# Post-norm decoder layer on eight cores: the first half of the self-attention queries in two pieces, the keys between them

## The chip, the cores and the metric

The kernel runs on the 8 cores of one Trainium2 chip. Each core takes one batch element and does the whole layer for it; the cores do not talk to each other. The metric is the device time of the slowest core, in microseconds (us). A profiled execution lists all instructions of every core with start and duration, counted from the core's own first instruction.

## The reference

Cut to what is computed, for one batch element x of 128 x 512 and a context of 128 x 512:

```
def attn(x):                                  # 32 query heads, 8 key heads, head width 16, causal
    q, k, v = x @ Wq, x @ Wk, x @ Wv
    q, k = rope(q), rope(k)                   # x1*cos - x2*sin, x1*sin + x2*cos
    return softmax(mask(q k^T / 4)) v @ Wo
x = layernorm(x + attn(x))
x = layernorm(x + cross_attention(x, concat(ctx, x)))     # 32 heads of 128, 4 key heads
x = layernorm(x + base(x) + 2 * top-2-of-8 LoRA experts(x))
```

All of it is float32. The change touches only `attn`, up to the softmax of the first 16 heads.

## The kernel before

Every engine has its program written out by hand, in order, with semaphores between them. An engine that waits holds up all that stands behind it in its own program.

Self-attention takes the 32 query heads in two halves of 16. A half is projected (`project_q`, 4 chunks of the contraction, 256 columns), rotated on VectorE (`rope_q`, with `rotate`, three products and a sum), transposed on TensorE (`transpose_q`) and copied with its scale into `qt` (`queries_scaled`, the first half on ScalarE, the second on VectorE). The keys are projected in one go (`project_k`), rotated in two halves (`rope_k`), each written twice with zeros between into `kpad`, transposed (`transpose_k`) and copied by ScalarE into `kt` (`keys_in_blocks`).

The scores come in eight waves of four heads. Wave w stands in the PSUM bank `SC[w % 4]`; a mask is written there first (`masked`), and the scores are added by matmuls on 32 rows of the array each (`scores`): a `half` has four such row groups (slots), and two matmuls on each. VectorE takes the negated maximum of each wave, ScalarE the exponentials (`exponentials(g)`), TensorE the transposes of the probabilities (`transpose_probs`), and then the values are weighed (`weigh_values`) and projected out (`project_out`).

What sets the order around the change:

- TensorE: warm-up matmuls on constants, three masks, `add_x` (x added into the output bank), then `project_q(0)`, `project_k`, and the rest as the function at the end of its block says. `transpose_probs(0)` stands behind `project_v`.
- ScalarE: `queries_scaled(0)`, `keys_in_blocks()` for both halves, then `exponentials(0)`, `exponentials(1)`, `probs_copy(0)` and so on.
- VectorE: `rope_q(0)`, `rope_k(0)`, `rope_k(1)`, two maxima, `rope_q(1)`, `values_in_blocks`, maximum 2, `queries_scaled(1)`.
- SyncE (SP) issues the loads: `xt`, the first half of the query weights in two transfers of two chunks, the K weights; then, each behind a wait, the second half's two transfers, the V weights (behind the landing of the K weights), the context and the weights of what follows.
- GpSimd makes the constants, then waits for the context (L352) and splits it and 72 weight pieces into a high and a low part (L363). Cross-attention uses these on TensorE (L402), three passes for each product.

The profile counts one fp32 matmul as two records, so a `scores` block of eight matmuls is sixteen records.

Of the kernel before, what the change touches and what calls it, by code (L numbers as in the profile page):

```python
# [17 lines left out]
F32 = mybir.dt.float32  # L18
# [3 lines left out]
ALU = mybir.AluOpType  # L22
# [4 lines left out]
P = 128  # L27
B, T, D = 8, 128, 512
C = D // P
# [52 lines left out]
def decoder(nc, x, xt_in, context, sa_wq, sa_wkv, sa_wo, stream, lora, base_b, table, out):  # L82
    with ExitStack() as ctx:
# [45 lines left out]
        qrot = sbuf("qrot", [P, 2, D // 2], F32, sa)  # L129
        kpad = sbuf("kpad", [P, 2, 2, NS // 2, 2, HD], F32, sa)  # L130
# [55 lines left out]
        xt_landed, k_ready, v_ready, q_ready = (sem(n) for n in ("xt_landed", "k_ready", "v_ready", "q_ready"))  # L186
        roped_k, roped_q, v_copied = sem("roped_k"), sem("roped_q"), sem("v_copied")
# [27 lines left out]
        QB, KEYB, VALB, QTB, KTB = bank[0:2], bank[6], bank[0], (bank[5], bank[1]), (bank[0], bank[6])  # L215
# [3 lines left out]
        WARM_START, WARM_NORM = 6, 6  # L219
# [65 lines left out]
        @block.sync  # L285
        def _(sp):
            def query_weights(a, half):
                chunks = slice(half * C // 2, (half + 1) * C // 2)
                sp.dma_start(wq[:, a, chunks, :], sa_wq[a, :, chunks, :]).then_inc(wq_in[2 * a + half], 16)  # L289
# [36 lines left out]
            sp.dma_start(out[:, HALVES[0]], y[:, HALVES[0]]).then_inc(stored, 16)  # L326
            sp.wait_ge(stored, 32)

        @block.gpsimd
        def _(pool):  # L330
# [16 lines left out]
            pool.memset(eps[:], EPS).then_inc(made, 1)  # L347
            pool.tensor_copy(identr[:], ident[:]).then_inc(identr_set, 1)
# [41 lines left out]
        def _(pe):  # L390
# [29 lines left out]
            def project_q(a, chunks):  # L420
                for c in chunks:
                    if c % (C // 2) == 0:
                        pe.wait_ge(wq_in[2 * a + c // (C // 2)], 16)
                    mm = pe.matmul(QB[a][:, 0:D // 2], xt[:, c, :], wq[:, a, c, :],
                                   start=(c == 0), stop=(c == C - 1), skip_group_check=True)
                    if c == C - 1:
                        mm.then_inc(q_ready, 1)
# [23 lines left out]
            def transpose_k(half):  # L451
                pe.wait_ge(roped_k, half + 1)
                transpose_blocks(KTB[half], [kpad[:, half, e].rearrange("p r e d -> p (r e d)") for e in range(2)])\
                    .then_inc(kt_ready, 1)

            def transpose_q(half):

                pe.wait_ge(roped_q, half + 1)
                transpose_blocks(QTB[half], [qrot[:, half, j * P:(j + 1) * P] for j in range(2)]).then_inc(qt_ready, 1)

            def masked(waves):

                for w in waves:
                    if w >= NS // 2:
                        pe.wait_ge(exp_done, w - NS // 2 + 1)
                    elif w == NS // 2 - 1:

                        pe.wait_ge(qt_copied, 1)
                    pe.matmul(SC[w % (NS // 2)][:], identb[:], maskb[:].unsqueeze(1).to_broadcast([P, GS, T]),  # L469
                              start=True, stop=False, skip_group_check=True)  # L470

            def scores(half, slots):


                pe.wait_ge(kt_copied, half + 1)
                pe.wait_ge(qt_copied, half + 1)
# [29 lines left out]
            def weigh_values(c):  # L506
# [3 lines left out]
                if c == 0:  # L510

                    pe.wait_ge(qt_copied, 2)
# [170 lines left out]
            project_v()  # L683
            transpose_probs(0)
            transpose_q(1)
# [89 lines left out]
        def _(act):  # L775
# [41 lines left out]
            def keys_in_blocks():  # L817

                for half in range(2):
                    act.wait_ge(kt_ready, half + 1)  # L820
                    copy(kt[:, half, :], KTB[half][:, 0:2 * T]).then_inc(kt_copied, 1)

            def queries_scaled(half):

                act.wait_ge(qt_ready, half + 1)
                copy(qt[:, 2 * half:2 * half + 2, :], QTB[half][:, 0:2 * T].rearrange("p (c n) -> p c n", c=2), HD ** -0.5)\
                    .then_inc(qt_copied, 1)
# [69 lines left out]
            queries_scaled(0)  # L897
            keys_in_blocks()
# [79 lines left out]
        def _(dve):  # L978
# [11 lines left out]
            def rotate(src, heads, part, beside):  # L990

                v, r1 = (t.rearrange("p (h d) -> p h d", h=heads) for t in (src, beside))
                r2 = rot2[:, part, 0:heads, :]
                cos = consts[:, C_COS:C_COS + HD].unsqueeze(1).to_broadcast([P, heads, HD])
                nsin = consts[:, C_NSIN:C_NSIN + HALF].unsqueeze(1).to_broadcast([P, heads, HALF])
                sin = consts[:, C_SIN:C_SIN + HALF].unsqueeze(1).to_broadcast([P, heads, HALF])
                dve.tensor_tensor(r1, v, cos, ALU.mult)
                dve.tensor_tensor(r2[:, :, 0:HALF], v[:, :, HALF:], nsin, ALU.mult)
                link(dve.tensor_tensor(r2[:, :, HALF:], v[:, :, 0:HALF], sin, ALU.mult))
                return r1, r2  # L1000

            def rope_k(half):

                r1, r2 = rotate(KEYB[:, half * KD // 2:(half + 1) * KD // 2], KV // 2, 2 + half, KEYB[:, 2 * KD + half * KD // 2:2 * KD + (half + 1) * KD // 2])
                for e in range(2):
                    last = dve.tensor_tensor(kpad[:, half, e, :, e, :], r1, r2, ALU.add)
                last.then_inc(roped_k, 1)

            def rope_q(half):

                dve.wait_ge(q_ready, half + 1)
                r1, r2 = (r.rearrange("p (r j e) d -> p r j (e d)", r=NS // 2, j=2)
                          for r in rotate(QB[half][:, 0:D // 2], H // 2, half, QB[half][:, D // 2:D]))
                dve.tensor_tensor(qrot[:, half].rearrange("p (j r n) -> p r j n", j=2, r=NS // 2), r1, r2, ALU.add)\
# [8 lines left out]
            def queries_scaled(half):  # L1023

                dve.wait_ge(qt_ready, half + 1)
                dve.tensor_scalar(qt[:, 2 * half:2 * half + 2, :], QTB[half][:, 0:2 * T].rearrange("p (c n) -> p c n", c=2),
# [131 lines left out]
            dve.wait_ge(made, 6)  # L1158
            dve.wait_ge(consts_in, 16)
# [130 lines left out]
```

## Time and profile before

| | us |
|---|---|
| median of 3 runs (lowest to highest) | 137.53 (137.14 to 138.15) |
| the profiled execution's own time | 138.34 |
| its span on the slowest core (core 1) | 136.5 |
| TensorE busy | 127.4 |
| GpSimd busy | 106.3 |
| ScalarE busy | 95.3 |
| VectorE busy | 86.4 |

The page shows the slowest core, core 1; the timelines below say which core they are of. The span runs from a core's first instruction to its last; the 1.8 us between span and time lie around it. PE is TensorE, ACT ScalarE, DVE VectorE, POOL GpSimd, SP SyncE, and a q behind the name is the engine's own sequencer.

### The profile page before, as it was taken

How to read it: one execution, taken by the hardware profiler on the slowest of the kernel's cores; microseconds unless marked ns; L12 is line 12 of the kernel's file. 1: busy time of each engine (PE TensorE's matmuls, PEld its weight loads, DVE VectorE, ACT ScalarE, POOL GpSimd, SP SyncE). 2: the span in 40 equal slices, each digit the busy share in tenths (PEclk: the TensorE clock that was granted, in tenths of full speed). 3: DMA queues.
4: the chain of work that ended last, by engine and by line, in shares of the span. 5: the costliest groups of instructions: out<-in, count | busy, mean ns of one | idle time of the engine just before them, and what ended most of it. 6: DMA issues, size and time to landing. Idle time of an engine off the chain costs nothing.

```text
span 136.5 us, 2509 instructions; the slowest of 8 cores (134.3 to 136.5 us)
## 1 busy us (share of the span) xinstructions
PE 127.4 (93%) x846; PEld 103.9 (76%) x846; DVE 86.4 (63%) x209; ACT 95.3 (70%) x232; POOL 106.3 (78%) x109
## 2 busy tenths in 40 slices
PE   7789699999999999999999999999999999999940
PEld 1576576576888889898899899988999888875820
DVE  0044698675522466877867777787887987637752
ACT  4002697895798899999788886999986544505271
POOL 7000299989999999999999999999999999940000
PEclk9999999999999999999999999999999999999996
DMA  3758999997864853854754664674675000000002
GB/s 98 195 175 182 270 332 239 383 324 271 221 202 204 302 154 163 307 166 156 293 187 158 274 194 158 269 216 144 254 283 185 6 0 0 0 5 0 0 0 77
DMA packets 5682, 24.06 MB, mean 176 GB/s; under 512 B 675, under 2 KB 1955, under 8 KB 3366
## 3 DMA queue, kind: packets, MB, share of 16 engines
q1 hardware_dynamic: 5382, 23.75, 52.6%
q10 hardware_dynamic: 288, 0.15, 0.4%
q8 instruction: 7, 0.11, 0.3%
q14 instruction: 5, 0.04, 0.1%
HBM read 23.64 MB, written 0.26 MB: 175 GB/s over the span
## 4 chain that ended last, share of the span: by engine, by line
PE 82%; DMA 10%; DVE 4%; SPq 1%; issue 1%; ACT 1%; DVEq 0%; ACTq 0%
PE bank L402 58%; PE bank L393 12%; DMA wkv<-in_wkv 10%; PE bank L502 3%; PE bank L760 3%; PE bank L529 2%; PE bank L480 2%; DVE stats L1057 1%; PE bank L753 1%; PE bank L441 1%; DVE share_of L1048 1%; PE bank L766 1%; PE bank L469 1%; SPq L289 1%; DVE pt L1034 1%
## 5 line engine op out<-in xcount | busy, mean ns | idle before, releaser
L363 POOL TENSOR_TENSOR wl<-raw,wh 128x512 fp32r<-128x512 f32 x72 | 90.2, 1327 | 1.0 <-ACT wh L779 0.5
L779 ACT ACTIVATE wh<-raw 128x512 fp32r<-128x512 f32 x66 | 36.5, 630 | 0.5 <-PE bank L402 0.5
L779 ACT ACTIVATE xpth<-bank 128x512 fp32r<-128x512 f32 x16 | 9.6, 598 | 11.5 <-PE bank L393 11.5
L402 PE MATMUL bank<-wh,xtl 128*128 128x512 f32 x40 | 17.1, 426 | 0.0
L402 PE MATMUL bank<-wl,xth 128*128 128x512 f32 x40 | 15.7, 394 | 0.0
L402 PE MATMUL bank<-wh,xth 128*128 128x512 f32 x40 | 15.7, 393 | 0.0
L1140 DVE TENSOR_SCALAR xp<-bank,xsum 128x256 f32<-128x256 f32 x32 | 14.0, 480 | 0.6
L867 ACT ACTIVATE bank<-bank,xmax 128x256 f32<-128x256 f32 x32 | 14.3, 449 | 0.0
L1131 DVE TENSOR_REDUCE xmax<-bank 128x2 f32<-128x512 f32 x16 | 11.0, 686 | 3.7 <-PE bank L402 3.7
L988 DVE TENSOR_TENSOR xptl<-bank,xpth 128x512 fp32r<-128x512 f32 x16 | 11.0, 688 | 3.2 <-ACT xpth L779 3.1
L402 PE MATMUL bank<-wl,xoh 128*128 128x512 f32 x32 | 12.8, 401 | 0.0
L402 PE MATMUL bank<-wh,xoh 128*128 128x512 f32 x32 | 12.5, 390 | 0.0
L1152 DVE CAST xoh<-bank 128x256 fp32r<-128x256 f32 x16 | 6.8, 424 | 7.4 <-PE bank L402 7.2
L402 PE MATMUL bank<-wh,xol 128*128 128x512 f32 x32 | 10.7, 390 | 0.0
L352 POOL CAST cxh<-cx_raw 128x512 fp32r<-128x512 f32 x1 | 0.6, 614 | 12.5 <-DMA cx_raw<-in_context 12.5
L393 PE MATMUL bank<-ident,xp 128*128 128x128 f32 x64 | 9.7, 274 | 0.0
L402 PE MATMUL bank<-kh,xql 128*128 128x256 f32 x32 | 9.5, 297 | 0.0
L402 PE MATMUL bank<-kh,xqh 128*128 128x256 f32 x32 | 9.1, 284 | 0.0
L402 PE MATMUL bank<-kl,xqh 128*128 128x256 f32 x32 | 9.0, 283 | 0.0
L813 ACT ACTIVATE probs<-bank,smax 128x128 f32<-128x128 f32 x32 | 8.9, 377 | 0.1
L402 PEld LDWEIGHTS bank<-wh,xth 128*128 128x128 f32 x40 | 7.5, 188 | 1.8
L882 ACT ACT_TABLE_LOAD x6 | 7.7, 1283 | 1.3 <-PEq L1283 1.2
(160 smaller groups left out, 286.1 us busy)
## 6 DMA issues: line engine op xcount, KB each, us to landing
raw<-in_stream SPq DMA_DIRECT2D x17, 1024.0 KB, 6.0
raw<-in_stream SPq DMA_DIRECT2D x4, 512.0 KB, 11.7
wq<-in_wq SPq DMA_DIRECT2D x4, 256.0 KB, 4.4
wo<-in_wo SPq DMA_DIRECT2D x1, 1024.0 KB, 11.6
raw<-in_lora SPq DMA_DIRECT2D x1, 528.0 KB, 4.0
wkv<-in_wkv SPq DMA_DIRECT2D x2, 256.0 KB, 6.6
xt<-in_xt SPq DMA_DIRECT2D x1, 256.0 KB, 3.1
cx_raw<-in_context SPq DMA_DIRECT2D x1, 256.0 KB, 7.4
```

What stands on the lines that cost most here:

```text
L363: pool.tensor_tensor(piece(wl, n, j), piece(raw, n, j), piece(wh, n, j).bitcast(F32), ALU.subtract).then_inc(w_split, 1)
L393: last = pe.transpose(dst[:, j * P:(j + 1) * P], s, ident[:])
L402: mm = pe.matmul(o, l, r, start=(first and i == 0), stop=(last and i == len(ops) - 1), skip_group_check=True)
L502: mm = pe.matmul(o[quad * QUAD:(quad + 1) * QUAD, 0:T], stationary(w, (1 - e) * HD), pt[:, w % 4, i, :], start=(e == 0), stop=(e == 1), sk ...
L779: return act.activation(o, i, ACT.Copy, scale=scale)
L813: last = act.activation(probs[:, g % 2, i, :], SC[g % len(SC)][:, i * T:(i + 1) * T], ACT.Exp, bias=smax[:, g % len(SC), i:i + 1])
L867: last = act.activation(s, s, ACT.Exp, bias=xmax[:, u % 2, j:j + 1], accum_out=xsum[:, u % 2, 0, j:j + 1])
L882: act.activation(unread[:, i:i + 1], eps[:], function)
L988: return dve.tensor_tensor(o, whole, high.bitcast(F32), ALU.subtract)
L1131: dve.tensor_reduce(xmax[:, u % 2, :], XS[u % 2][:, :].rearrange("p (j k) -> p j k", j=2), AX_X, ALU.max, negate=True).then_inc(xmax_set, 1)
L1140: last = dve.tensor_scalar(xp[:, u % 2, j, :], XS[u % 2][:, j * KEYS:(j + 1) * KEYS], xsum[:, u % 2, 1, j:j + 1], None, ALU.mult)
L1152: dve.tensor_copy(xoh[:, u % OUT_SLOTS], XO[:, 0:2 * T]).then_inc(xo_hi, 1)
```

## The change

The first half of the queries becomes two pieces of eight heads each (128 columns). The second half stays whole. The load of the first half is cut by columns rather than by chunks, and the K weights are issued between the two pieces. The V weights and the context are issued behind the landing of the second piece instead of that of the K weights.

On TensorE, three warm-ups, two masks, two more warm-ups and half of `add_x` come first; then piece 0, the rest of `add_x`, the keys, the transposes of piece 0, piece 1. The first scores are taken for row groups 0 and 1, then (behind the transposes of piece 1, one chunk of the second half's projection and the other two masks) for groups 2 and 3. `transpose_k(1)` stands behind these. `transpose_probs(0)` moves ahead of `project_v`.

A piece fills only its own two row groups of the transposed queries; the others of `qrot_first` are cleared once by GpSimd, and ScalarE copies 64 rows of each piece. `rotate` makes its two half-width products in one operation, and the keys are written into `kpad` by one sum instead of two. The banks of the projections and transposes change accordingly.

```diff
@@ banks
-        QB, KEYB, VALB, QTB, KTB = bank[0:2], bank[6], bank[0], (bank[5], bank[1]), (bank[0], bank[6])
+        QB, KEYB, VALB, QTB, KTB = (bank[0], bank[5], bank[1]), bank[6], bank[0], (bank[4], bank[5], bank[1]), (bank[0], bank[6])
-        WARM_START, WARM_NORM = 6, 6
+        WARM_START, WARM_X, WARM_NORM = 3, 2, 6
@@ block.sync
+            def first_query_weights(piece):
+                cols = slice(piece * P, (piece + 1) * P)
+                sp.dma_start(wq[:, 0, :, cols], sa_wq[0, :, :, cols]).then_inc(wq_in[piece], 16)
             sp.dma_start(xt[:], xt_in).then_inc(xt_landed, 16)
-            query_weights(0, 0)
-            query_weights(0, 1)
+            first_query_weights(0)
             sp.dma_start(wkv[:, :, 0:KD], sa_wkv[:, :, 0:KD]).then_inc(wk_in, 16)
+            first_query_weights(1)
             sp.wait_ge(wq_in[0], 16)
-            query_weights(1, 0)
+            second_query_weights(0)
+            sp.wait_ge(wk_in, 16)
+            second_query_weights(1)
             sp.wait_ge(wq_in[1], 16)
-            query_weights(1, 1)
-            sp.wait_ge(wk_in, 16)
             sp.dma_start(wkv[:, :, KD:2 * KD], sa_wkv[:, :, KD:2 * KD]).then_inc(wv_in, 16)
@@ block.gpsimd
+            pool.memset(qrot_first[:], 0.0).then_inc(q_cleared, 1)
@@ block.tensor
+            def project_first_q(piece):
+                pe.wait_ge(wq_in[piece], 16)
+                for c in range(C):
+                    mm = pe.matmul(QB[piece][:, 0:P], xt[:, c, :], wq[:, 0, c, piece * P:(piece + 1) * P],
+                                   start=(c == 0), stop=(c == C - 1), skip_group_check=True)
+                mm.then_inc(q_ready, 1)
...
-            masked(range(NS // 2 - 1))
-            add_x(range(C))
-            project_q(0, range(C))
+            masked((0, 1))
+            warm_up(WARM_X)
+            add_x((0, 1))
+            project_first_q(0)
+            add_x((2, 3))
             project_k()
-            transpose_q(0)
-            project_q(1, (0,))
-            masked((NS // 2 - 1,))
+            transpose_first_q(0)
+            project_first_q(1)
             transpose_k(0)
-            project_q(1, (1,))
-            scores(0, range(NS // 2))
+            scores(0, (0, 1))
+            transpose_first_q(1)
+            project_second_q((0,))
+            masked((2, 3))
+            scores(0, (2, 3))
             transpose_k(1)
-            project_q(1, (2, 3))
+            project_second_q((1, 2, 3))
+            transpose_probs(0)
             project_v()
-            transpose_probs(0)
-            transpose_q(1)
+            transpose_second_q()
             transpose_probs(1)
@@ block.scalar
-            queries_scaled(0)
-            keys_in_blocks()
+            first_queries_scaled(0)
+            keys_in_blocks(0)
+            first_queries_scaled(1)
+            keys_in_blocks(1)
             exponentials(0)
@@ block.vector
-            rope_q(0)
+            rope_first_q(0)
             dve.wait_ge(k_ready, 1)
             rope_k(0)
+            rope_first_q(1)
             rope_k(1)
             negated_maximum(0)
             negated_maximum(1)
-            rope_q(1)
+            rope_second_q()
             values_in_blocks()
             negated_maximum(2)
-            queries_scaled(1)
+            second_queries_scaled()
```

## Rows read from the trace of the kernel before

**Rows 1.** The page, chain that ended last, its shares of the span by line

```profile
PE bank L402 58%; PE bank L393 12%; DMA wkv<-in_wkv 10%; PE bank L502 3%; PE bank L760 3%; PE bank L529 2%; PE bank L480 2%; DVE stats L1057 1%; PE bank L753 1%; PE bank L441 1%; DVE share_of L1048 1%; PE bank L766 1%; PE bank L469 1%; SPq L289 1%; DVE pt L1034 1%
```

**Rows 2.** Cores: span and mean granted TensorE clock of each

```profile
core 1: 136.5 us, clock 0.992
...
core 5: 134.3 us, clock 0.996
```

**Rows 3.** Timeline: start, duration, instruction; block S on cores 0, 1, 5

```profile
17.06 1.13 PE L480 MATMUL bank<-kt,qt 32*128 32x256 f32 x8
...
18.03 1.13 PE L480 MATMUL bank<-kt,qt 32*128 32x256 f32 x8
...
15.79 1.13 PE L480 MATMUL bank<-kt,qt 32*128 32x256 f32 x8
```

**Rows 4.** Waits of TensorE, whole span, core 1: total, times, longest

```profile
PE bank L441 <- DMA wkv<-in_wkv: 1.1, 1, 1.1
```

**Rows 5.** Timeline of core 0, first keys to second scores block

```profile
10.24 0.36 DVE L1006 TENSOR_TENSOR kpad<-bank,rot 128x64 f32<-128x64 f32 x2
...
11.08 0.38 PE L393 MATMUL bank<-ident,kpad 128*128 128x128 f32 x2
...
11.93 1.15 PE L480 MATMUL bank<-kt,qt 32*128 32x256 f32 x16
13.01 0.44 PE L393 MATMUL bank<-ident,kpad 128*128 128x128 f32 x2
...
13.28 1.03 PE L424 MATMUL bank<-wq,xt 128*128 128x256 f32 x4
13.48 0.38 ACT L779 ACTIVATE kt<-bank 128x256 f32<-128x256 f32 x1 [1.60 <-PE bank L393]
13.82 2.17 ACT L813 ACTIVATE probs<-bank,smax 128x128 f32<-128x128 f32 x8
14.15 1.05 PE L441 MATMUL bank<-wkv,xt 128*128 128x128 f32 x8
...
15.04 0.63 PE L393 MATMUL bank<-ident,probs 128*128 128x128 f32 x4
...
16.54 0.59 PE L469 MATMUL bank<-maskb,identb 128*128 128x512 bf16 x2
```

**Rows 6.** Timeline of core 1, the V projection and the copy of the values

```profile
15.41 1.16 PE L441 MATMUL bank<-wkv,xt 128*128 128x128 f32 x8 [1.12 <-DMA wkv<-in_wkv]
...
16.60 0.29 DVE L1020 COPY vpad<-bank 128x128 f32<-128x128 f32 x1 [1.00 <-PE bank L441]
```

**Rows 7.** Timelines: first core 0, a window (PE busy, granted clock, DMA), then core 1

```profile
0.78 2.72 PE L417 MATMUL bank<-const-bfloat16-1.0 128*1 128x512 bf16 x6 [0.78 <-PEq L1283]
...
4.68 1.92 PE L448 MATMUL bank<-ident,xt 128*128 128x128 f32 x8
6.39 2.07 PE L424 MATMUL bank<-wq,xt 128*128 128x256 f32 x8
8.30 1.05 PE L432 MATMUL bank<-wkv,xt 128*128 128x128 f32 x8
...
5.00:6.00 1.00, 1.00 (x7) 1.00 0.74 156
...
1.92 0.29 POOL L340 CAST identb<-ident 128x128 bf16<-128x128 f32 x1
...
4.62 1.05 PE L448 MATMUL bank<-ident,xt 128*128 128x128 f32 x8
6.44 1.99 PE L424 MATMUL bank<-wq,xt 128*128 128x256 f32 x8 [0.77 <-DMA wq<-in_wq]
```

**Rows 8.** Timeline of core 0, SyncE's issues, each right behind a landing

```profile
5.45 0.33 SPq L289 DMA_DIRECT2D wq<-in_wq  x1
...
6.14 0.33 SPq L289 DMA_DIRECT2D wq<-in_wq  x1
7.09 0.55 SPq L301 DMA_DIRECT2D wkv<-in_wkv  x1
```

More of the change, by code:

```diff
@@ L128, in decoder @@
         rot2 = sbuf("rot2", [P, 4, H // 2, HD], F32, sa)
-        qrot = sbuf("qrot", [P, 2, D // 2], F32, sa)
-        kpad = sbuf("kpad", [P, 2, 2, NS // 2, 2, HD], F32, sa)
+        qrot_first = sbuf("qrot_first", [P, 2, D // 2], F32, sa)
+        qrot = sbuf("qrot", [P, D // 2], F32, sa)
+        kpad = sbuf("kpad", [P, 2, 2, KV + 1, HD], F32, sa)
         qt = sbuf("qt", [P, C, T], F32, sa)
@@ L417, in warm_up, with project_second_q @@
                     pe.matmul(unread_bank[0:1, :], column, row, start=True, stop=True)
-            def project_q(a, chunks):
+            def project_first_q(piece):
[4 more added lines that the diff above has]
+                mm.then_inc(q_ready, 1)
+            def project_second_q(chunks):
                 for c in chunks:
                     if c % (C // 2) == 0:
-                        pe.wait_ge(wq_in[2 * a + c // (C // 2)], 16)
-                    mm = pe.matmul(QB[a][:, 0:D // 2], xt[:, c, :], wq[:, a, c, :],
+                        pe.wait_ge(wq_in[2 + c // (C // 2)], 16)
+                    mm = pe.matmul(QB[2][:, 0:D // 2], xt[:, c, :], wq[:, 1, c, :],
                                    start=(c == 0), stop=(c == C - 1), skip_group_check=True)
@@ L452, in transpose_k, with transpose_first_q, transpose_second_q @@
                 pe.wait_ge(roped_k, half + 1)
-                transpose_blocks(KTB[half], [kpad[:, half, e].rearrange("p r e d -> p (r e d)") for e in range(2)])\
+                transpose_blocks(KTB[half], [kpad[:, half].rearrange("p e r d -> p (e r d)")[:, e * P:(e + 1) * P] for e in range(2)])\
                     .then_inc(kt_ready, 1)
-            def transpose_q(half):
-                pe.wait_ge(roped_q, half + 1)
-                transpose_blocks(QTB[half], [qrot[:, half, j * P:(j + 1) * P] for j in range(2)]).then_inc(qt_ready, 1)
+            def transpose_first_q(piece):
+                pe.wait_ge(roped_q, piece + 1)
+                transpose_blocks(QTB[piece], [qrot_first[:, piece, j * P:(j + 1) * P] for j in range(2)]).then_inc(qt_ready, 1)
+            def transpose_second_q():
+                pe.wait_ge(roped_q, 3)
+                transpose_blocks(QTB[2], [qrot[:, j * P:(j + 1) * P] for j in range(2)]).then_inc(qt_ready, 1)
             def masked(waves):
@@ L465, in masked @@
                         pe.wait_ge(exp_done, w - NS // 2 + 1)
+                    elif w == NS // 2 - 2:
+                        pe.wait_ge(qt_first, 1)
                     elif w == NS // 2 - 1:
-                        pe.wait_ge(qt_copied, 1)
+                        pe.wait_ge(qt_first, 2)
                     pe.matmul(SC[w % (NS // 2)][:], identb[:], maskb[:].unsqueeze(1).to_broadcast([P, GS, T]),
@@ L475, in scores @@
                 pe.wait_ge(kt_copied, half + 1)
-                pe.wait_ge(qt_copied, half + 1)
+                if half == 0:
+                    pe.wait_ge(qt_first, slots[-1] // 2 + 1)
+                else:
+                    pe.wait_ge(qt_copied, 1)
                 for j in range(2):
@@ L510, in weigh_values @@
                 if c == 0:
-                    pe.wait_ge(qt_copied, 2)
+                    pe.wait_ge(qt_copied, 1)
                     pe.wait_ge(made, 11)
@@ L815, in exponentials, with keys_in_blocks, first_queries_scaled @@
                 last.then_inc(exp_done, 1)
[L817 to L827, printed above, removed]
+            def keys_in_blocks(half):
+                act.wait_ge(kt_ready, half + 1)
+                copy(kt[:, half, :], KTB[half][:, 0:2 * T]).then_inc(kt_copied, 1)
+            def first_queries_scaled(piece):
+                act.wait_ge(qt_ready, piece + 1)
+                rows = slice(piece * P // 2, (piece + 1) * P // 2)
+                copy(qt[rows, 0:2, :], QTB[piece][rows, 0:2 * T].rearrange("p (c n) -> p c n", c=2), HD ** -0.5)\
+                    .then_inc(qt_first, 1)
             def probs_copy(g):
@@ L988, in low, with rotate @@
                 return dve.tensor_tensor(o, whole, high.bitcast(F32), ALU.subtract)
-            def rotate(src, heads, part, beside):
+            def rotate(src, heads, part, beside, start=0):
                 v, r1 = (t.rearrange("p (h d) -> p h d", h=heads) for t in (src, beside))
[L993 to L996, printed above, removed]
+                r2 = rot2[:, part, start:start + heads, :]
+                cos, sines = (consts[:, o:o + HD].unsqueeze(1).to_broadcast([P, heads, HD]) for o in (C_COS, C_SIN))
+                v4, s4, r4 = (t.rearrange("p h (u d) -> p h u d", u=2) for t in (v, sines, r2))
                 dve.tensor_tensor(r1, v, cos, ALU.mult)
-                dve.tensor_tensor(r2[:, :, 0:HALF], v[:, :, HALF:], nsin, ALU.mult)
-                link(dve.tensor_tensor(r2[:, :, HALF:], v[:, :, 0:HALF], sin, ALU.mult))
+                link(dve.tensor_tensor(r4[:, :, ::-1, :], v4, s4, ALU.mult))
                 return r1, r2
@@ L1004, in rope_k, with rope_first_q, rope_second_q @@
                 r1, r2 = rotate(KEYB[:, half * KD // 2:(half + 1) * KD // 2], KV // 2, 2 + half, KEYB[:, 2 * KD + half * KD // 2:2 * KD + (half + 1) * KD // 2])
[L1005 to L1011, printed above, removed]
+                r1, r2 = (r.unsqueeze(1).to_broadcast([P, 2, NS // 2, HD]) for r in (r1, r2))
+                dve.tensor_tensor(kpad[:, half, :, 0:KV:2, :], r1, r2, ALU.add).then_inc(roped_k, 1)
+            def rope_first_q(piece):
+                dve.wait_ge(q_ready, piece + 1)
+                r1, r2 = (r.rearrange("p (r j e) d -> p r j (e d)", r=NS // 4, j=2) for r in rotate(
+                    QB[piece][:, 0:P], H // 4, 0, QB[piece][:, D // 2:D // 2 + P], piece * H // 4))
+                slots = slice(piece * NS // 4, (piece + 1) * NS // 4)
+                dve.tensor_tensor(qrot_first[:, piece].rearrange("p (j r n) -> p r j n", j=2, r=NS // 2)[:, slots], r1, r2,
+                                  ALU.add)\
+                    .then_inc(roped_q, 1)
+            def rope_second_q():
+                dve.wait_ge(q_ready, 3)
                 r1, r2 = (r.rearrange("p (r j e) d -> p r j (e d)", r=NS // 2, j=2)
-                          for r in rotate(QB[half][:, 0:D // 2], H // 2, half, QB[half][:, D // 2:D]))
-                dve.tensor_tensor(qrot[:, half].rearrange("p (j r n) -> p r j n", j=2, r=NS // 2), r1, r2, ALU.add)\
+                          for r in rotate(QB[2][:, 0:D // 2], H // 2, 1, QB[2][:, D // 2:D]))
+                dve.tensor_tensor(qrot[:].rearrange("p (j r n) -> p r j n", j=2, r=NS // 2), r1, r2, ALU.add)\
                     .then_inc(roped_q, 1)
@@ L1021, in values_in_blocks, with second_queries_scaled @@
                     .then_inc(v_copied, 1)
-            def queries_scaled(half):
-                dve.wait_ge(qt_ready, half + 1)
-                dve.tensor_scalar(qt[:, 2 * half:2 * half + 2, :], QTB[half][:, 0:2 * T].rearrange("p (c n) -> p c n", c=2),
+            def second_queries_scaled():
+                dve.wait_ge(qt_ready, 3)
+                dve.tensor_scalar(qt[:, 2:4, :], QTB[2][:, 0:2 * T].rearrange("p (c n) -> p c n", c=2),
                                   HD ** -0.5, None, ALU.mult).then_inc(qt_copied, 1)
```

6 lines of the change are left out of this document (4 added, 2 removed).

## Prediction

> **What bounds the kernel now.** I read the chain of waits first. Most of it is one line, L402, the split-precision matmuls of cross-attention [rows 1]: behind self-attention TensorE works without a pause. The change ends before that, so the question is what its stage passes on. For this I set two views side by side, the spans of the cores [rows 2] and, in their timelines, the start of the second half's first scores block, L480 x8, which I call S [rows 3]. Core 1 has S = 18.03 and a span of 136.5; core 5 has 15.79 and 134.3. The differences are 118.47 and 118.51. So a span is S + 118.5 on the earliest and the latest core: whatever delays S delays the end one to one. (The profiled execution took 138.34 us, 0.81 over the median of 137.53; I add the change of the span to the median.)
>
> Could GpSimd swallow a shift? It splits weights nearly without pause from the landing of the context on, and the new SP order issues that transfer behind a wait for the second query piece. But TensorE has five waits in the whole trace and none is for GpSimd; the longest, 1.1 us, is for the V weights [rows 4]. And S + 118.5 holds on cores whose S differs by 2.2 us. I therefore cost the later context, stream and `wo` transfers at nothing. If that cover goes, each late microsecond of GpSimd counts in full.
>
> Next I read S backwards on core 0, which has no DMA wait there [rows 5]. First scores start at 11.93 (call it F), exponentials at 13.82, S at 17.06: F to S is 5.13. On core 1 the V weights come late, at 15.41 [rows 6], and S is 1 us later.
>
> **The change from F to S.** This is where I find the loss. In the new TensorE order `transpose_k(1)` stands behind the second scores block, and ScalarE's order is still both query copies and both key copies, then `exponentials(0)`. So the first exponential waits for all of this, on one queue:
>
> - Scores on two row groups. The sixteen-record block on four groups lasts 1.15 us, the eight-record block on two groups 1.13 [rows 3, 5]: half the work takes the same time. The next instruction starts 1.08 after the block (11.93 to 13.01). Two blocks: 2.16 instead of 1.08.
> - Between them the transposes of the second piece (13.01 to 13.28, 0.27), one chunk of the second projection (two chunks 13.28 to 14.15, so 0.44) and two masks (16.54 to 17.06, 0.52): 1.23. ScalarE's copy of the second piece (0.47 from transpose to copy and 0.38 in it, as for the keys) ends 0.85 after its transposes, about when the second mask wants its bank; no added wait.
> - Second-half key transposes to their copy 0.47 (13.01 to 13.48), copy to first exponential 0.34 (13.48 to 13.82).
>
> Sum: F to exponentials 1.08 + 1.23 + 1.08 + 0.47 + 0.34 = 4.20, against 1.89: +2.31. The maxima on VectorE end well inside that.
>
> Behind it, `transpose_probs(0)` is now ahead of `project_v`. It starts at the end of the first wave's exponentials: between 1.09 (half of the 2.17 of two waves) and 1.22 (13.82 to 15.04, where TensorE may have been late itself); I take 1.2. Four transposes are twice 0.27, 0.54. From `project_v` to S it is 2.62 (15.41 to 18.03 on core 1): projection to value copy 1.19, value copy to S 1.43, the latter through VectorE's maximum and query scaling and the transposes that wait for the bank [rows 3, 6]. Moving four transposes ahead does not shorten this, as the value copy is its limit. Sum: 4.36.
>
> F to S becomes 4.20 + 4.36 = 8.56, against 5.13: **+3.43**. The V weights are wanted at F + 5.94, about 16 to 17, so their wait on core 1 is gone.
>
> **The change up to F.** This is where the gain is. Ahead of the first projection stand now seven wide matmuls and half of `add_x`, where nine and all of it stood. Six wide ones took 2.72, so about 0.43 each; three end at 2.1, `identb` is there at 2.21, and the other four end about 4.0 [rows 7]. On core 0 the first projection began at 6.39 only because `add_x` ran until then; on core 1 it waited for its weights until 6.44 [rows 7]. The first half's weights landed on core 0 at 5.45 and 6.14, the K weights at 7.09 [rows 8].
>
> The pieces are cut by columns, so a piece is 512 runs of 512 bytes where a half was 128 of 2 KB. The K weights have that form: 0.95 behind their forerunner (6.14 to 7.09), the 2 KB half 0.69 (5.45 to 6.14). Its price thus lies between 0 and, if the queue is full, some 0.9 a piece (a whole further interval); I take the difference, 0.26, about 0.3. The Trainium skill's page DMA: Bandwidth & Descriptors (Specifications) gives 512 bytes as enough for line rate, by which the pieces would land as the halves did and the sum be 0.3 lower; the trace disagrees by those 0.26 us.
>
> First piece at 5.75 on core 0 and 6.74 on core 1. Then eight projection records and four of `add_x`, 0.11 each (1.05 for eight on core 1): 1.31. K starts at 7.06 and 8.05, against 8.30 before on core 0. K (0.9, as 14.15 to 15.04), piece transposes 0.27, second piece's projection 0.9, then key transposes to F 0.85 (11.08 to 11.93): 2.92. The second piece lands near 7.09 + 0.5 = 7.6, before it is wanted at 8.2. F is 10.0 on core 0 (11.93 before) and 11.0 on core 1.
>
> **Sum.** S is 10.0 + 8.56 = 18.6 on core 0 (+1.5), 11.0 + 8.56 = 19.6 on core 1, the slowest (+1.5). 137.53 + 1.53 = **139.1 us**.
>
> The second half's query weights are issued at the landings of the first piece and of K, about 6 and 7, where they were issued at 5.45 and 6.14 [rows 8], and are wanted later than before, at F + 1.4 and F + 3.7; no wait of TensorE is for them now, and I cost them at nothing too.
>
> At nothing I cost as well: one VectorE operation less per rotation and one key add less (two took 0.36 [rows 5]): VectorE is done before TensorE comes to the transposes, for TensorE's queue is longer than VectorE's there; the `qrot_first` clear on GpSimd, done by about 4 us, long before the first rotation. Without that cover each costs its few tenths.
>
> **Rivals.**
>
> - *The clock stays low.* The granted clock reads 1.00 on core 0 while these run, yet eight equal `add_x` records took 1.92 on core 0 and 1.05 on core 1 [rows 7]: 1.2 and 2.4 GHz. On both, TensorE had been nearly without a pause since 0.78. The new string has breaks ahead of `xt` and of the first piece. If a core stays at 1.2 GHz through first piece and `add_x`, 12 records cost 0.105 more each, 1.3; with K's eight, 2.1. Time 140.4 to 141.2. The slowest core of eight pays it. For it: core 0 was slow until 6.4 even with the old string. Against: core 1 was fast by 4.6.
> - *Pieces land like halves*, and core 1's late landing is chance. A piece then costs nothing extra, F is 9.7 to 10.7 and S 18.3 to 19.3: 137.8 to 138.8. This is what the Trainium skill's rule above would make of the load.
> - *Not slower: the V weights' wait decides.* Core 1 has 1.1 us of it and loses it [rows 4]. With weights as early as possible K starts at about 6.2, F is 9.1, S 17.7: 137.2. It decides once F is below 18.03 - 8.56 = 9.5 on every core. Against: K weights landed at 7.09.
> - *The change doesn't bring the scores forward*: K and second piece land so late that F stays 11.9. S 20.5, 140.0.
>
> **How the numbers follow.** The measurement can tell about 1%, 1.4 us, so the bounds are 136.2 and 138.9. Forecast 0.45 (its own range 138.3 to 139.9), clock 0.25, landing 0.18, V weights 0.08, nothing brought forward 0.04. Slower by over 1%: clock and nothing-forward whole, and 0.32 of the forecast: 0.61. Faster by over 1% needs F at 8.1, before K could be done: 0.04. The rest, 0.35, is within. The range 137.8 to 141.0 leaves out the V case and the extreme of the clock case.
>
> **What would show it.** Right: first scores about 1 to 2 us earlier, first exponential 4.2 behind them and not earlier than before, S 8.5 behind them, no TensorE wait for V weights, span still S + 118.5. Wrong: exponentials starting before the second scores block, F under 9.5, or a wait of TensorE for GpSimd's split.

## The result and the profile after

The changed kernel takes 140.57 us (median of 4 runs, 139.56 to 140.91) against 137.56 (4 runs beside it): 1.0204 times the time, interval 1.0165 to 1.0242. It is slower by 3.0 us; 139.1 was predicted, so the direction and the range held, and the change of 1.5 that was forecast is half of the measured one. Medians and ratios here and below leave out executions in which one die ran at a granted clock of about 0.82 (some 154 us), and one of the first experiment that was over 1.5% above the fastest of its kernel.

The profiled execution of the changed kernel took 139.56 us, the lowest of the four. Its chain that ended last, shares by engine and by line (line numbers have moved: L402 is now L409, L480 is L505):

```profile
PE 86%; DMA 4%; DVE 4%; ACT 2%; issue 1%; SPq 1%; DVEq 0%; ACTq 0%
PE bank L409 57%; PE bank L400 13%; DMA wkv<-in_wkv 4%; PE bank L505 3%; PE bank L527 3%; PE bank L789 3%; PE bank L554 2%; DVE stats L1095 1%; PE bank L491 1%; PE bank L782 1%; PE bank L446 1%; ACT probs L842 1%; DVE share_of L1086 1%; PE bank L455 1%; PE bank L430 1%
```

Against [rows 1], which is core 1's page where this is core 5's, the loads have a smaller share (4% of `wkv`, 10% before), the scores (L505) have 3% where they had 2%, the masks (L491) 1% as before, and cross-attention has its place (57%, 58% before). Spans of three cores, which answer to [rows 2]:

```profile
core 0: 136.9 us, clock 0.991
core 1: 137.1 us, clock 0.991
...
core 5: 137.8 us, clock 0.989
```

Core 5, which was the earliest core, is now the latest. The timeline shows why the stage got longer and why core 5 lost most. First core 0 from its start to the second half's first scores block (S), as in [rows 3, 5, 7]; the last two lines are core 5's:

```profile
4.18 0.96 PE L462 MATMUL bank<-ident,xt 128*128 128x128 f32 x4
5.73 1.16 PE L430 MATMUL bank<-wq,xt 128*128 128x128 f32 x8 [0.59 <-DMA wq<-in_wq]
7.17 1.06 PE L446 MATMUL bank<-wkv,xt 128*128 128x128 f32 x8
8.28 1.06 PE L430 MATMUL bank<-wq,xt 128*128 128x128 f32 x8
10.03 1.13 PE L505 MATMUL bank<-kt,qt 32*128 32x256 f32 x8 [0.47 <-ACT kt L808]
11.10 0.44 PE L400 MATMUL bank<-ident,qrot_first 128*128 128x128 f32 x2
11.37 0.60 PE L438 MATMUL bank<-wq,xt 128*128 128x256 f32 x2
11.80 0.59 PE L491 MATMUL bank<-maskb,identb 128*128 128x512 bf16 x2
12.33 1.13 PE L505 MATMUL bank<-kt,qt 32*128 32x256 f32 x8
13.39 0.44 PE L400 MATMUL bank<-ident,kpad 128*128 128x128 f32 x2
13.67 1.46 PE L438 MATMUL bank<-wq,xt 128*128 128x256 f32 x6
14.15 2.17 ACT L842 ACTIVATE probs<-bank,smax 128x128 f32<-128x128 f32 x8
15.33 0.66 PE L400 MATMUL bank<-ident,probs 128*128 128x128 f32 x4 [0.21 <-ACT probs L842]
15.83 1.06 PE L455 MATMUL bank<-wkv,xt 128*128 128x128 f32 x8
16.72 0.38 PE L400 MATMUL bank<-ident,qrot 128*128 128x128 f32 x2
17.36 0.63 PE L400 MATMUL bank<-ident,probs 128*128 128x128 f32 x4 [0.25 <-DVE vpad L1058]
17.82 0.59 PE L491 MATMUL bank<-maskb,identb 128*128 128x512 bf16 x2
18.35 1.13 PE L505 MATMUL bank<-kt,qt 32*128 32x256 f32 x8
...
7.80 1.16 PE L446 MATMUL bank<-wkv,xt 128*128 128x128 f32 x8 [1.15 <-DMA wkv<-in_wkv]
...
10.76 1.13 PE L505 MATMUL bank<-kt,qt 32*128 32x256 f32 x8 [0.47 <-ACT kt L808]
```

The same two instructions on core 5 of the kernel before:

```profile
7.68 1.16 PE L432 MATMUL bank<-wkv,xt 128*128 128x128 f32 x8 [0.76 <-DMA wkv<-in_wkv]
...
10.65 1.15 PE L480 MATMUL bank<-kt,qt 32*128 32x256 f32 x16
```

On core 0 first scores (F) went from 11.93 to 10.03. On core 5 they went from 10.65 to 10.76: they had waited for the K weights, and still do. Over the eight cores F fell from 11.50 to 10.38 in the mean, 1.12. From F to S it is 8.32 on every core, where core 0 had 5.13. So S is later on all of them: 18.70 in the mean against 16.76.

On core 0 the added 3.19 can be read line by line, from start to start. The second scores block is 1.06 (12.33 to 13.39), the transposes of the second piece 0.27, two more masks 0.53, two more chunks of the second projection 1.22 (0.43 and 1.66 now, 0.87 for two before; 0.21 of it is a wait for the probabilities), and the last transposes 0.10 more. Not all of it is moved work. New on TensorE are the second block (1.06) and the second piece's transposes (0.27): each piece is transposed as two blocks of 128 columns, as the whole half was, so the transposes of the first half are there twice. Two masks (0.53) and two chunks (0.87) used to stand ahead of F and now stand behind it. That is 1.33 and 1.40; the 0.46 left over is as much as the two waits that the lines show, for the probabilities (0.21) and for the values (0.25).

Behind S next to nothing changed: span minus S is 118.60 to 118.73 on the eight cores (118.44 to 118.61 before).

Together this makes +2.0 for the middle one of the eight cores: about 135.3 before, 137.3 to 137.4 in the four executions. The metric is the slowest core. It was 137.8 in the profiled execution but 138.9, 139.1 and 138.6 in the others, 1.3 to 1.9 above the middle; before, it was mostly some 0.5 above (1.2 in the execution of [rows 2], where core 1 waited for the V weights). That is the other 1.0 of the 3.0.

### The profile page after: what moved, and what is told of

It is laid out like the page before. It is cut to its first block, busy times and chain, and to the rows that moved or that the text cites. A ratio compares the mean times of both kernels' runs of the same rounds, so it can differ in the third digit from the quotient of the medians.

```text
span 137.8 us, 2528 instructions; the slowest of 8 cores (136.9 to 137.8 us)
## 1 busy us (share of the span) xinstructions
PE 128.9 (94%) x855; PEld 105.0 (76%) x855; DVE 86.4 (63%) x206; ACT 95.6 (69%) x233; POOL 106.8 (78%) x110
## 4 chain that ended last, share of the span: by engine, by line
PE 86%; DMA 4%; DVE 4%; ACT 2%; issue 1%; SPq 1%; DVEq 0%; ACTq 0%
PE bank L409 57%; PE bank L400 13%; DMA wkv<-in_wkv 4%; PE bank L505 3%; PE bank L527 3%; PE bank L789 3%; PE bank L554 2%; DVE stats L1095 1%; PE bank L491 1%; PE bank L782 1%; PE bank L446 1%; ACT probs L842 1%; DVE share_of L1086 1%; PE bank L455 1%; PE bank L430 1%
## 5 line engine op out<-in xcount | busy, mean ns | idle before, releaser
L409 PE MATMUL bank<-wh,xtl 128*128 128x512 f32 x40 | 17.0, 426 | 0.0
L409 PE MATMUL bank<-wh,xth 128*128 128x512 f32 x40 | 15.8, 394 | 0.0
L409 PE MATMUL bank<-wl,xth 128*128 128x512 f32 x40 | 15.7, 393 | 0.0
L409 PE MATMUL bank<-wl,xoh 128*128 128x512 f32 x32 | 12.8, 401 | 0.0
L409 PE MATMUL bank<-wh,xoh 128*128 128x512 f32 x32 | 12.5, 390 | 0.0
L409 PE MATMUL bank<-wh,xol 128*128 128x512 f32 x32 | 10.7, 390 | 0.0
L409 PE MATMUL bank<-kh,xql 128*128 128x256 f32 x32 | 9.5, 297 | 0.0
L409 PE MATMUL bank<-kh,xqh 128*128 128x256 f32 x32 | 9.1, 284 | 0.0
L409 PE MATMUL bank<-kl,xqh 128*128 128x256 f32 x32 | 9.0, 283 | 0.0
L409 PEld LDWEIGHTS bank<-wh,xth 128*128 128x128 f32 x40 | 7.5, 188 | 1.8
L1027 DVE TENSOR_TENSOR bank<-bank,consts 128x128 f32<-128x128 f32 (+2 forms) x5 | 1.5, 297 | 11.3 <-PE bank L430 6.8
```

What stands on the lines that cost most here:

```text
L409: mm = pe.matmul(o, l, r, start=(first and i == 0), stop=(last and i == len(ops) - 1), skip_group_check=True)
```

## The experiments

**One scores block again.** The changed kernel, with the first scores taken at once for all four row groups, where the second block stands:

```diff
-            scores(0, (0, 1))
             transpose_first_q(1)
...
-            scores(0, (2, 3))
+            scores(0, range(NS // 2))
```

> The changed kernel, but the first scores in one block on four row groups, at the place of the second block (the block on groups 0 and 1 alone is left out and its work done there). F is the start of the first scores, E that of the first exponential, S that of the second half's first scores; in the changed kernel's trace core 0 has F 10.03, E 14.15, S 18.35. Both theories (that E decides S, and that the length of TensorE's own queue between F and S does) give back the second block: F about 11.3 (it waits for the second piece's copy), E about 13.2, S about 17.4, so 0.9 to 1.0 us less than the changed kernel, about 139.6 us. If the split of the row groups costs nothing: the time stays at 140.6.

139.51 us, 1.0157 (1.0120 to 1.0194). Timeline of core 2, first scores and S:

```profile
11.97 1.15 PE L505 MATMUL bank<-kt,qt 32*128 32x256 f32 x16
...
18.07 1.13 PE L505 MATMUL bank<-kt,qt 32*128 32x256 f32 x8
```

Sixteen records on four groups last 1.15 where eight on two last 1.13. F to S falls to 6.10, but S is 17.84 to 18.70 on the five cores that were not late, 18.23 in the mean, only some 0.5 under the changed kernel's mean of 18.70, since the transposes in front of the block now wait for the rotation of the second piece (0.69 on core 0). In the profiled execution cores 3, 4 and 5 were later than the others (spans 138.1, 138.0, 139.9). The K projection took 1.78 to 1.91 on them and 1.16 on cores 0 and 6: the clock, as read further down. On core 5 the first piece came 1.15 late besides.

**The V projection ahead of the first transposes of probabilities**, as before the change:

```diff
-            transpose_probs(0)
             project_v()
+            transpose_probs(0)
```

> The changed kernel with one thing undone: the V projection stands ahead of the transposes of the first probabilities again. E stays at F + 4.1. Theory that E decides: from E to S it is then 3.3 instead of 4.2 (the transposes of wave 1 wait for its exponentials, E + 2.2, then transposes, two masks), S 0.9 earlier. Theory of TensorE's queue: its two short waits in front of these go, S 0.6 to 0.7 earlier. Both about 139.8 us. If the V weights' landing (12 to 14 us in the changed kernel) decides: TensorE waits for them again and S stays, 140.6.

139.51 us, 1.0164 (1.0104 to 1.0223). Timeline of core 1:

```profile
10.47 1.13 PE L505 MATMUL bank<-kt,qt 32*128 32x256 f32 x8 [0.47 <-ACT kt L808]
...
15.40 1.05 PE L455 MATMUL bank<-wkv,xt 128*128 128x128 f32 x8
...
18.15 1.13 PE L505 MATMUL bank<-kt,qt 32*128 32x256 f32 x8
```

F to S is 7.68, 0.64 less than in the changed kernel. The projection starts at 15.40 without a wait, and both short waits of the changed order (0.21 for the probabilities, 0.25 for the values) are gone. The intervals of this kernel's time and of the changed one's overlap, so the reading goes by F to S.

**The second half's key transposes early.** The changed kernel with `transpose_k(1)` right behind the transposes of the second piece, so that ScalarE comes to the first exponential sooner:

```diff
             transpose_first_q(1)
+            transpose_k(1)
...
-            transpose_k(1)
```

> The changed kernel with the second half's key transposes right behind the transposes of the second query piece, ahead of the second scores block, so that the first exponential no longer stands behind that block. E falls from F + 4.1 to about F + 2.3 in either theory. Theory that E decides S, as the prediction put it (S = E + 4.4): S 1.8 earlier, 138.7 us. Theory that TensorE's queue decides: nothing has left the queue between F and S, only its waits for E (0.2) and a little more can go, S 0.2 to 0.5 earlier, 140.1 to 140.4 us.

140.38 us, 1.0212 (1.0194 to 1.0230): no gain. Timeline of core 1, then the starts of cores 6 and 7, which are read further down:

```profile
10.22 1.13 PE L505 MATMUL bank<-kt,qt 32*128 32x256 f32 x8 [0.47 <-ACT kt L808]
12.44 2.17 ACT L842 ACTIVATE probs<-bank,smax 128x128 f32<-128x128 f32 x8
12.73 1.13 PE L505 MATMUL bank<-kt,qt 32*128 32x256 f32 x8
13.79 1.56 PE L438 MATMUL bank<-wq,xt 128*128 128x256 f32 x6
15.19 0.60 PE L400 MATMUL bank<-ident,probs 128*128 128x128 f32 x4
18.15 1.13 PE L505 MATMUL bank<-kt,qt 32*128 32x256 f32 x8
...
4.57 1.22 PE L462 MATMUL bank<-ident,xt 128*128 128x128 f32 x4 [0.33 <-DMA xt<-in_xt]
5.81 2.08 PE L430 MATMUL bank<-wq,xt 128*128 128x128 f32 x8
7.68 1.06 PE L462 MATMUL bank<-ident,xt 128*128 128x128 f32 x4
8.53 1.43 PE L446 MATMUL bank<-wkv,xt 128*128 128x128 f32 x8
...
4.17 1.22 PE L462 MATMUL bank<-ident,xt 128*128 128x128 f32 x4
5.19 1.36 PE L430 MATMUL bank<-wq,xt 128*128 128x128 f32 x8
6.39 0.61 PE L462 MATMUL bank<-ident,xt 128*128 128x128 f32 x4
6.83 1.06 PE L446 MATMUL bank<-wkv,xt 128*128 128x128 f32 x8
```

The exponentials start 2.22 behind F instead of 4.12, and S comes 7.93 behind it instead of 8.32. Being 1.9 earlier with the exponentials is worth 0.4, about what the two short waits had cost (0.21 and 0.25). On none of the eight cores does the trace mark a wait of TensorE between F and S, so it is its own queue that sets S.

**Pieces and the short start, with everything else of the stage as it was**: one scores block, two chunks of the second projection ahead of it, V ahead of the probabilities.

```diff
-            scores(0, (0, 1))
             transpose_first_q(1)
-            project_second_q((0,))
-            masked((2, 3))
-            scores(0, (2, 3))
+            project_second_q((0,))
+            project_second_q((1,))
+            masked((2, 3))
+            scores(0, range(NS // 2))
             transpose_k(1)
-            project_second_q((1, 2, 3))
-            transpose_probs(0)
+            project_second_q((2, 3))
             project_v()
+            transpose_probs(0)
```

> The changed kernel's first 9 us (pieces, short start, keys between), then the old order: two chunks of the second half's projection ahead of the scores, the scores in one block on four row groups, the V projection ahead of the transposes of the probabilities. Theory that the loss lies between F and S: F about 11.4, S about 5.1 behind it as before the change, so S 16.5 on a core like core 0 and some 17.2 on the latest, 137.0 to 137.6 us, level with or just under the kernel before. Theory that the loss lies in the start (a slow clock or late pieces on the slowest core, which the profiled execution did not catch): it stays over 138.5 us.

138.79 us, 1.0096 (1.0078 to 1.0115). Timeline of core 5:

```profile
10.43 0.44 PE L400 MATMUL bank<-ident,qrot_first 128*128 128x128 f32 x2 [0.25 <-DVE qrot_first L1043]
...
11.66 1.15 PE L505 MATMUL bank<-kt,qt 32*128 32x256 f32 x16
...
16.80 1.13 PE L505 MATMUL bank<-kt,qt 32*128 32x256 f32 x8
```

F to S is 5.14, as before the change. But F is 11.6 to 12.3 (13.39 on core 6), where the kernel before has 11.50 in the mean: once the second piece has to be there, cutting the queries in two brings F nothing. The middle core is at 135.6; the slowest, core 6, at 137.0.

**What the slowest core pays.** The start of the third experiment is that of the changed kernel. There, on core 6, `add_x` (four records) begins at 4.57, behind a wait of 0.33 for `xt`, and the eight records of the first piece last 2.08. On core 7 `add_x` begins at 4.17, without that wait, and they last 1.36. The granted clock of both, in the windows from 5 (core 6) or 6 us (core 7) to 7 us (columns: stretch, its length, TensorE's busy time and records, granted clock, DMA share, GB/s):

```profile
5.00:6.00 1.00, 0.98 (x5) 1.00 0.62 157
6.00:7.00 1.00, 1.00 (x5) 1.00 0.96 242
...
6.00:7.00 1.00, 1.00 (x11) 1.00 0.81 205
```

The clock column reads 1.00 on both, with 5 records in the stretch from 6 to 7 us on core 6 and 11 on core 7. The four records of `add_x` behind the piece take 0.85 on core 6 (7.68 to 8.53) and 0.44 on core 7 (6.39 to 6.83), 0.21 and 0.11 each: 1.2 and 2.4 GHz. Core 0 has the same slow records. Cores 0 and 6 have F at 11.72 and 11.77 and spans of 138.1 and 138.3; core 7 has 9.69 and 136.1.

A wait alone does not decide it. Core 7 of the changed kernel ran its `add_x` as slowly as core 6 did here, waited longer, and had the higher level behind the wait:

```profile
4.17 1.22 PE L462 MATMUL bank<-ident,xt 128*128 128x128 f32 x4
6.16 1.16 PE L430 MATMUL bank<-wq,xt 128*128 128x128 f32 x8 [0.76 <-DMA wq<-in_wq]
```

The next kernels ask whether the short start is the cause. The first two add four wide matmuls to it, once in the changed kernel and once in the fourth one, with one scores block:

```diff
-        WARM_START, WARM_X, WARM_NORM = 3, 2, 6
+        WARM_START, WARM_X, WARM_NORM = 3, 4, 6
...
             add_x((0, 1))
+            warm_up(2)
             project_first_q(0)
```

> The changed kernel with four more wide warm-up matmuls in its start: two more ahead of add_x, and two between the first half of add_x and the first piece, where TensorE stood idle. Nothing behind the first piece differs. Theory that part of the time comes from cores whose TensorE stays at 1.2 GHz beyond the first piece (the execution that was profiled had none, others have a slowest core of 138.6 to 139.1 us beside medians near 137.2): no core has such a start any more, the slowest span is 137.3 to 137.9 us as in the profiled execution, the time 139.2 to 139.7. If late landings make the slowest cores: nothing changes, 140.4 to 140.7, or it is a little more for the added matmuls.

139.99 us, 1.0193 (1.0170 to 1.0216). The slowest core is at 138.1 to 138.2 in all four executions (137.8 to 139.1 without the fill), the middle one at 137.4 to 138.0, a little later, as the added matmuls hold up the first piece: on core 2 it starts at 7.13, without a wait. In time this cannot be told from the changed kernel, whose interval it overlaps.

> The same four warm-up matmuls in the kernel that has the pieces, but one first scores block and the V projection ahead of the transposes (138.79 us; its slowest core 137.0, with TensorE at 1.2 GHz through the K projection, the others 135.3 to 136.1). Theory of the clock: slowest span 135.8 to 136.2, time 137.5 to 137.9, level with the kernel before. Theory of late landings: 138.6 to 138.9.

138.23 us, 1.0056 (1.0036 to 1.0076), 0.6 less than without (1.0078 to 1.0115); slowest core 136.2 to 136.4 where it was 136.9 to 137.1.

The third puts the short start alone into the kernel before. Ahead of `add_x` stand then seven wide matmuls instead of nine: one is left out, and the third mask has moved behind the projection.

```diff
-        WARM_START, WARM_NORM = 6, 6
+        WARM_START, WARM_X, WARM_NORM = 3, 2, 6
...
-            masked(range(NS // 2 - 1))
-            add_x(range(C))
+            masked((0, 1))
+            warm_up(WARM_X)
+            add_x((0, 1))
             project_q(0, range(C))
+            add_x((2, 3))
+            masked((2,))
```

> The kernel before with the changed kernel's start alone: three warm-ups, two masks, two warm-ups and half of add_x ahead of the first projection, the other half and the third mask behind it. Halves, one scores block and all orders behind are as before. If the short start brings a gain by itself: the first projection starts at the landing of its weights, K 0.3 to 0.6 us earlier, 137.0 to 137.3 us. Theory of the clock: some cores stay at 1.2 GHz through the first projection (1.9 us more for it), so F on them is 1 to 2 us later, the slowest span 136.5 to 138, the time 138.2 to 139.5.

138.72 us against 137.44, 1.0095 (1.0072 to 1.0119). Timeline of core 1 in its profiled execution, in which every core had the higher level from the K projection on (eight records in 1.05 to 1.16):

```profile
4.82 1.89 PE L424 MATMUL bank<-wq,xt 128*128 128x256 f32 x8
...
10.18 1.15 PE L480 MATMUL bank<-kt,qt 32*128 32x256 f32 x16
```

So F can be 10.18 with whole halves and all four row groups. That execution took 137.64; in the other four the slowest core was at 136.6 to 137.0, with one to three cores above 136, while the middle one was at 134.8 to 135.5, level with the kernel before (134.6 to 135.4). The short start costs the metric 1.3 us, through single cores. None of the four has a trace, so that these cores were at the lower level is inferred from the slow cores of the other kernels.

**Half of `add_x` behind the projection, with all nine wide matmuls kept**, in the kernel before:

```diff
-            add_x(range(C))
+            add_x((0, 1))
             project_q(0, range(C))
+            add_x((2, 3))
```

> The kernel before with the second half of add_x moved behind the first projection, and all nine wide matmuls left in front: the part of the changed kernel's start that does not leave TensorE idle. Theory that the start gains what add_x held up and loses only where TensorE gets breaks: on cores with a slow start the first projection begins up to 0.9 us earlier, K then waits for its weights (7 to 8 us); S 0.2 to 0.4 earlier on the middle core, no core later than before, 137.1 to 137.4 us. If the break before the first weights is enough for a slow clock: some core at 136.5 us or more, 138.2 to 138.8 us.

137.39 us against 137.59, 0.9982 (0.9957 to 1.0007). The slowest core was above 136.0 in one of twelve executions (136.6). Against the kernel with the short start it says that the split of `add_x` costs nothing; having fewer wide matmuls ahead of it does.

**Pieces in runs of 2 KB**: the changed kernel, with each piece stored together.

```diff
-                cols = slice(piece * P, (piece + 1) * P)
-                sp.dma_start(wq[:, 0, :, cols], sa_wq[0, :, :, cols]).then_inc(wq_in[piece], 16)
+                sp.dma_start(wq_first[:, piece], rows[:, piece]).then_inc(wq_in[piece], 16)
```

> The changed kernel with the first half's query weights laid out so that each piece is one run of 2 KB a row in memory and on the chip, instead of four of 512 bytes; only these two transfers differ. If the short runs cost what the prediction took (0.3 us a piece): first piece, K weights and second piece land 0.3, 0.3 and 0.6 us earlier, F and the time 0.3 us less, about 140.3. If short runs go as fast as long ones: landings and time stay, 140.6. If they cost a whole interval (0.9): F waits less for K, up to 0.9 less, 139.7.

140.73 us, 1.0216 (1.0103 to 1.0329): not to be told from the changed kernel. Read from the issue that waits for each landing, the first piece lands at 4.88 in the mean of eight cores where the 512-byte runs land at 5.33, the second at 7.86 against 8.22. On single cores of the changed kernel the first piece lands between 4.52 and 6.13, and there is one trace of each, so the price of a short run stays open. Cores 2 and 7 had spans of 138.3 and 139.3. The start of core 7:

```profile
5.20 1.22 PE L463 MATMUL bank<-ident,xt 128*128 128x128 f32 x4 [0.96 <-DMA xt<-in_xt]
6.21 1.91 PE L431 MATMUL bank<-wq,xt 128*128 128x128 f32 x8
```

Again a wait for `xt`, and behind it records at the lower level.

**VectorE's savings alone**, one operation less in a rotation and one sum for the keys, in the kernel before:

```diff
-                dve.tensor_tensor(r2[:, :, 0:HALF], v[:, :, HALF:], nsin, ALU.mult)
-                link(dve.tensor_tensor(r2[:, :, HALF:], v[:, :, 0:HALF], sin, ALU.mult))
+                link(dve.tensor_tensor(r4[:, :, ::-1, :], v4, s4, ALU.mult))
...
-                for e in range(2):
-                    last = dve.tensor_tensor(kpad[:, half, e, :, e, :], r1, r2, ALU.add)
+                dve.tensor_tensor(kpad[:, half, :, 0:KV:2, :], r1, r2, ALU.add).then_inc(roped_k, 1)
```

> The kernel before with the changed kernel's VectorE part alone: the two half-width products of a rotation in one operation, the keys written into their padded tile by one sum. If VectorE's rotations were hidden, as the prediction costed them: 137.5 us, no change. If the first rotation lies on the way to the first scores (in the trace of before TensorE waits 0.6 us for it): two rotations about 0.1 shorter each on that way, S 0.1 to 0.25 earlier, 137.3 us.

137.48 us against 137.59, 1.0004 (0.9971 to 1.0036). Both of these edits in one kernel:

> The two parts together on the kernel before: add_x split, rotations and key sum shortened. As a sum of the two: 0.3 to 0.6 us under the kernel before, 136.9 to 137.2 us. If the K weights' landing holds both: like the better of the two alone.

137.52 us, 0.9987 (0.9966 to 1.0007). No kernel of these is measurably faster than the one before.

## Why the prediction came out as it did

- **The law of the tail held.** Span is S + 118.6 to 118.7. TensorE waits neither for GpSimd nor for the second half's weights, so nothing at those places was the right price.
- **F on core 0 was right, on the other cores not.** 10.03 came against 10.0. But core 1, which was to be the slowest with 11.0, had 10.05: its late landing did not recur. And core 5 gained nothing, as K lands there at 7.80 and F follows 2.96 later, as it did before the change (2.97, from 7.68 to 10.65). The sum took two cores that had been late; it holds only where TensorE's start, and not the K weights, had been the limit. On the cores in the mean it is 1.12. On core 5 the fourth rival, nothing brought forward, is what happened.
- **F to S was right in size, 8.32 against 8.56, and wrong in its reason.** F to the first exponential measured 4.12 (4.20 forecast), and from there to S 4.20 (4.36). The step from there, that S follows from the exponentials, fell with the third experiment: it took 1.9 off the one and 0.4 off the other. That the sum came out near all the same is luck: the second block, the masks and the chunk that I counted up to the exponentials happen to stand in TensorE's queue up to S too.
- **"Moving four transposes ahead does not shorten this" missed that it lengthens it.** With V first, F to S is 0.64 less (second experiment). I had taken the path from the V projection to S to be unmoved and the transposes to be a term of 0.54 that had to stand somewhere.
- **The wait for the V weights went, as forecast.** L455 shows no wait on any core of the changed kernel. It could bring something only on core 1, the one core on which S had come later by that wait (F to S 6.13 against 5.13); there S went from 18.03 to 18.37 instead of by the 1.9 of the mean. On core 0 V is simply wanted 1.7 us later (15.83 against 14.15).
- **The clock was mis-sized: a rival of 0.25 and nothing in the sum.** The sum was made with one core's full speed, while the metric takes the slowest of eight. Three of four executions had a slowest core 1.3 to 1.9 above the middle. The measured 140.57 lies in the range of that rival, 140.4 to 141.2, and outside the forecast's own, 138.3 to 139.9; the profiled execution, which had no such core, is inside it with 139.56. That the short start makes such cores is shown in the kernel before, by adding it (+1.3) and by splitting `add_x` without it (nothing), and by the fill (-0.6 with one block). That the three executions of the changed kernel which have no trace were late for that reason is inferred from the same start in the third and seventh experiments.
- **The price of a piece, 0.26, is neither shown nor refuted.** The landings of the seventh experiment are 0.45 (first piece) and 0.36 (second) earlier with long runs, within what single cores differ by; its time cannot show 0.3. The rule of the Trainium skill (page DMA: Bandwidth & Descriptors, Specifications), that 512 bytes are enough for line rate, would give 0; these landings lean the other way and do not settle it. The first piece mattered: on cores 0, 3, 6 and 7 of the changed kernel TensorE waited for it (0.31 to 0.76) and not for K; on cores 1, 2, 4 and 5 it waited for K (0.48 to 1.15). K, issued one transfer sooner, landed at 7.33 in the mean instead of 7.62, on core 0 at 7.04 instead of 7.09.
- **VectorE's savings and the cleared `qrot_first` were worth nothing**, as costed: the ninth kernel shows the first, and as for the second, the clear ends at 3.81 on core 0 while VectorE, which waits for it, starts its first rotation at 7.02, released by TensorE's projection.

Put together: +2.0 on the middle core where the sum had +1.5, and about 1.0 of the slowest core above it, which the sum left out. What in the start decides whether a core speeds up in time was not tried by itself and stays open: the slow cores named had waited for `xt` (0.33, 0.96) or for the first piece (1.15, core 5 of the first experiment), but core 7 of the changed kernel waited 0.76 for its piece and was fast behind it, and core 0, whose `add_x` was partly at the higher level (0.96), waited 0.59 and was fast behind it too.

## What to carry to other kernels

A start made earlier on one engine is worth only what the work behind it does not give back: list all that this engine has to do between that start and the next fixed point, in the new order, and compare it with the old list. Scores taken on two of four row groups cost a whole block, and a half piece was transposed at the price of the whole. And where the metric is the slowest of eight cores, work a change out on early and late cores alike, and count matmuls that only keep TensorE busy in the start as work that the slowest core needs.

## What was not expected of the hardware

The granted clock of a stretch reads 1.00 while matmuls of one shape run at half their speed: in the first 9 us the level is to be read from the spacing of equal records (0.21 us for 128 columns on core 6 of the third experiment, 0.11 at full speed), not from that column. And having two wide matmuls of some 0.43 us each fewer ahead of `add_x` in the kernel before, on an engine that had nothing else to do there, made the whole kernel 1.3 us slower, through one to three of eight cores in an execution.
